# Router scores as 512-column products, turned afterwards, and late scatters ahead of the first tiles' answers

## The chip, the core and the metric

The kernel runs on one core of a Trainium2 chip. The metric is the time of one execution on the device in microseconds (us); lower is better. A core has TensorE (PE, the matrix products; its weight loads are listed as PEld), VectorE (DVE), ScalarE (ACT), GpSimd (POOL), and SyncE (SP), which only issues DMA transfers. Each engine works through its own instructions in order, and semaphores make one engine wait for another. POOL also issues the indirect DMAs: scatters, whose target rows come from a list of indices.

## The reference

A transformer block on 8 sequences of 512 tokens with 128 features: attention with 16 heads, then a mixture of 8 experts. What matters here is the second half. From each token come 8 router scores, the two best experts are chosen, and the token's output is their weighted sum. The reference computes all experts and masks; the weights of all but two are zero.

```python
score = jax.nn.relu(xf @ rw1 + rb1) @ rw2 + rb2          # 512 hidden values, 8 scores
_, topi = jax.lax.top_k(score, 2)
mask = zeros(score.shape, bool).at[arange(T)[:, None], topi].set(True)
gate = jax.nn.softmax(jnp.where(mask, score, -inf), axis=-1)
for e in range(8):
    h = jax.nn.relu(xf @ W1[e] + b1[e])
    out = out + gate[:, e:e + 1] * (h @ W2[e] + b2[e])
```

## The kernel before

The first 800 us are attention; the change doesn't touch them. `mix_experts` has two stages.

**Routing** goes over the sequences b = 0 to 7 in steps s = 2 to 10, with several sequences in work at once: step s measures sequence s, splits sequence s - 1, and computes the scores of sequence b = s - 2. Each engine has its own loop over s, and the order of the calls in that loop is the order of its work.

- TensorE (L1396 ff.): turn the attention's result of sequence s (`turn_acc`), turn the rows of b (`turn_rows`), the hidden products of the router (`route_hidden`, 12 products of 512 columns: each of 4 blocks in three split parts), turn sequence s - 1 (`ln_turn`), count places (`position`), then `route_scores`: for 4 blocks of 128 tokens, 4 products each, with the hidden values stationary and 8 columns of weights moving. The result is 128 tokens x 8 scores in a bank of PSUM.
- VectorE (L1301 ff.): `add_and_measure`, `ln_rows` (the normalised rows), `find_slots` for a group of sequences whose places are counted, `ln_split`, `copy_scores` (adds the bias rb2, which lies on all 128 partitions), `whole_tiles` once, and at the end of a group `pick`, the choice of two experts in some 16 small steps. Groups are the sequences 0-1, 2-3, 4, 5-6 and 7 (`PICKS`).
- POOL (L1098 ff.): `ln_rstd` of sequence b (a power), with scatters between: 4, 6 and 6 of them ahead of the powers of sequences 5, 6 and 7, then 24 more. A scatter writes 128 records (token, weight, row number) to their `slots` in DRAM. Each of the 8 sequences has 8 scatters. The first 40 (sequences 0 to 4, "early") must land before the first tile is loaded; the 24 of sequences 5 to 7 are "late".

**Tiles**: 39 tiles of 256 records, each of one expert. The first 13 (`FULL_TILES`) are filled by early sequences alone; tile 13 and all after it need the late scatters too. TensorE at step i turns tile i, makes the hidden values of tile i - 1 and the answers of tile i - 2. ScalarE rounds the hidden values to the split type (`r_hi`) and VectorE makes the rest (`r_lo`), both needed for the answers; from tile 13 on the rounding of each tile's second half is POOL's (L1114). VectorE adds bias and weight into `answer`, and POOL scatters the two halves of an answer to DRAM (L1121), which frees the buffer. At POOL's step i come the rounding of tile i - 1, both answers of tile i - 3, then 2 late scatters (4 at steps 1 and 2) until the 24 are sent. SP loads a tile's weights four tiles ahead and its records up to `IN` = 8 tiles ahead, after the answer in that buffer has been sent; at i = 13 it waits for all late scatters. `OUT` = 4 buffers hold answers.

When all answers have landed, they are loaded back and added to the rows: the tail, some 25 us.

Of the kernel before, what the change touches and what calls it, by code (L numbers as in the profile page):

```python
# [10 lines left out]
U32 = mybir.dt.uint32  # L11
# [7 lines left out]
E, F = 8, 512  # L19
# [77 lines left out]
def build(nc, x, W_K, W_Q, W_V, W_O, rw1, rb1, rw2, rb2, W1, b1, W2, b2, c, wmod, out):  # L97
# [9 lines left out]
    with ExitStack() as whole:  # L107
        def sb(name, shape, dt=F32):
# [11 lines left out]
            rw2=sb("rw2_sb", [P, FT, E]), rb1=sb("rb1_sb", [P, FT]), rb2=sb("rb2_sb", [P, E]),  # L120
# [96 lines left out]
def prepare(nc, dram, keep):  # L217
    ident, mod, aw, mask = keep["ident"], keep["mod"], keep["aw"], keep["mask"]
    with ExitStack() as part:
# [41 lines left out]
        def _(sp):  # L261
            with nc.allow_non_contiguous_dma("rows of weights and biases"):
# [10 lines left out]
                sp.dma_start(keep["rb2"][:], dram["rb2"].unsqueeze(0).to_broadcast([P, E])).then_inc(r_loaded, 16)  # L273
# [632 lines left out]
def mix_experts(nc, dram, keep):  # L906
    hT, acc, x, ident = (keep[n] for n in ("hT", "acc", "x", "ident"))
    with ExitStack() as part:
# [10 lines left out]
        IN, W1S, OUT = 8, 4, 4  # L919
# [31 lines left out]
        with ExitStack() as early:  # L951
            def routing(name, shape, dt=F32):
                return early.enter_context(nc.sbuf_tensor(name, shape, dt))

            relu = [routing(f"relu{q}", [P, FT, S]) for q in (1, 0)][::-1]

# [18 lines left out]
        scored, score_ready = sem("scored2"), sem("score_ready")  # L975
# [15 lines left out]

        PER_STEP = [4, 6, 6]

        COUNTED = [[hi for lo, hi in PICKS].index(EARLY), len(PICKS) - 1]
# [69 lines left out]
        def _(pool):  # L1064
# [44 lines left out]
            for i in range(1, N + 3):  # L1109
# [5 lines left out]
                m = i - 3  # L1115
                if 0 <= m < N:
                    for j in range(HALVES):
                        pool.wait_ge(t_answer, m * HALVES + j + 1)
                        row = picked_up[m % IN][:, j, AT_ROW:AT_ROW + 1].bitcast(U32)

                        nc.gpsimd.indirect_dma_start(out=dram["answers"], out_offset=bass.IndirectOffsetOnAxis(ap=row, axis=0),  # L1121
                                                     in_=answer[m % OUT][:, j, :], in_offset=None, bounds_check=CHOICES * TOKENS - 1,
                                                     oob_is_err=False).then_inc(answered[m % OUT], 16)
                scatters(4 if i < 3 else 2)
# [58 lines left out]
        def _(vec):  # L1183
            def copy_scores(b):
                vec.wait_ge(scored, b + 1)
                nc.vector.tensor_tensor(score[:, tiles_of(b), :], ps_score[:, 0:NT * E].rearrange("p (t e) -> p t e", t=NT),
                                        keep["rb2"][:].unsqueeze(1).to_broadcast([P, NT, E]), ALU.add).then_inc(score_ready, 1)
# [112 lines left out]
            for s in range(LAG, B + LAG + 1):  # L1300
# [4 lines left out]
                if g is not None:  # L1305
                    find_slots(g)
# [159 lines left out]
```

## Time and profile before

| | us |
|---|---|
| median of 3 runs | 1092.79 (1092.77 to 1093.52) |
| the profiled execution | 1091.63 |
| its span, first to last instruction | 1089.8 |
| attention and preparation | to 800 |
| routing, until the last early scatter | 800 to 889.3 |
| tiles 0 to 12 | 893.9 to 943 |
| no tile in TensorE | 943 to 959 |
| tiles 13 to 38 | 959 to 1062 |
| answers back and output | to 1089.8 |

Over the span TensorE is busy 91%, VectorE 81%, ScalarE 75%, POOL 49%. These shares say little, because attention is most of the span and has another limit; what the change can do has to be read from the stretch after 800 us, and there from the wait that ends last. In a profile, the line of a group is where the instruction is written; "<-" after an idle time names what the engine waited for.

### The profile page before, as it was taken

Reading aid. Unit: us, or ns where it says so; the run is one execution under the profiler, and the core shown is the slowest. Engines: PE = TensorE matmul, PEld = TensorE weight load, DVE = VectorE, ACT = ScalarE, POOL = GpSimd, SP = SyncE. Lnnn points to the kernel's source line nnn. Section 1 sums busy time; section 2 is a strip of 40 time slices with the busy share of each in tenths; the row PEclk is TensorE's granted clock in tenths of the full one; section 3 lists DMA queues with packets and bytes.
Section 4 is the critical chain, followed back from the end, with each engine's and each line's share of the span. In section 5 each row is a group of like instructions: output and inputs, shape, how many; then the busy total and the mean of one; then the engine's idle time right before and its main releaser. Section 6 shows DMA issues by size and latency. Waiting matters only on the chain. (4 is left out here: it accounts for less than half of the span.)

```text
span 1089.8 us, 27178 instructions
## 1 busy us (share of the span) xinstructions
PE 993.1 (91%) x6744; PEld 926.9 (85%) x6744; DVE 879.9 (81%) x2560; ACT 818.4 (75%) x2060; POOL 538.0 (49%) x834
## 2 busy tenths in 40 slices
PE   3599999999999999999999999999989959679980
PEld 3379999999999999999999999999968859679980
DVE  5878998989989989889899898998856637557775
ACT  2578888888888888888888888888854518668870
POOL 4234444444544444544445444454424674768881
PEclk9689999999999999999999999999997858989995
DMA  8164544554445545445454454544360139578836
GB/s 180 55 170 126 139 141 119 145 161 129 132 130 139 155 117 153 121 128 169 128 138 141 116 146 143 146 134 111 83 193 21 62 99 279 177 246 276 247 110 231
DMA packets 121566, 159.01 MB, mean 146 GB/s; under 512 B 19835, under 2 KB 75022, under 8 KB 121520
## 3 DMA queue, kind: packets, MB, share of 16 engines
q1 hardware_dynamic: 113712, 147.91, 48.0%
q0 software_dynamic: 4544, 8.47, 2.2%
q10 hardware_dynamic: 3264, 2.10, 0.7%
q8 instruction: 19, 0.31, 0.1%
q14 instruction: 27, 0.22, 0.1%
HBM read 46.26 MB, written 39.13 MB: 78 GB/s over the span
## 5 line engine op out<-in xcount | busy, mean ns | idle before, releaser
L628 POOL TENSOR_SCALAR probs<-probs,inv_sum 128x512 f32<-128x512 f32 (+3 forms) x512 | 266.4, 533 | 394.7 <-DVE inv_sum L751 394.7
L708 ACT ACTIVATE probs<-probs,neg_max 128x512 f32<-128x512 f32 (+3 forms) x512 | 285.2, 567 | 5.3 <-DVE neg_max L766 3.7
L747 DVE TENSOR_TENSOR pt_lo<-ps_probsT,pt_hi 128x896 fp32r<-128x896 f32 (+1 forms) x256 | 207.7, 822 | 63.2 <-ACT pt_hi L687 59.7
L766 DVE CUSTOM_DVE_ANT_0 probs<-ps_scores,mask 128x512 f32<-128x512 f32 (+3 forms) x512 | 238.0, 484 | 12.7 <-PE ps_scores L840 6.2
L687 ACT ACTIVATE pt_hi<-ps_probsT 128x896 fp32r<-128x896 f32 (+1 forms) x256 | 166.6, 703 | 104.9 <-PE ps_probsT L862 104.9
L92 PE MATMUL ps_out<-pt_hi,v_hi 128*128 128x256 f32 (+2 forms) x512 | 166.6, 325 | 2.3 <-DVE pt_lo L747 2.2
L93 PE MATMUL ps_out<-pt_lo,v_hi 128*128 128x256 f32 (+2 forms) x512 | 165.8, 324 | 0.0
L94 PE MATMUL ps_out<-pt_hi,v_lo 128*128 128x256 f32 (+2 forms) x512 | 165.8, 324 | 0.0
L839 PE MATMUL ps_scores<-k_twice,q_both 128*128 128x256 f32 (+2 forms) x512 | 163.6, 331 | 1.5 <-DMA k_pad<-k_lo 1.2
L862 PE MATMUL ps_probsT<-ident,probs 128*128 128x128 f32 x1280 | 160.8, 272 | 0.5 <-POOL probs L628 0.5
L840 PE MATMUL ps_scores<-k_pad,q_both 128*128 128x256 f32 (+2 forms) x512 | 161.1, 325 | 0.0
L862 PEld LDWEIGHTS ps_probsT<-ident,probs 128*128 128x128 f32 x1280 | 143.9, 140 | 2.0 <-POOL probs L628 0.8
L839 PEld LDWEIGHTS ps_scores<-k_twice,q_both 128*128 128x128 f32 x512 | 97.4, 190 | 10.6 <-issue 1.4
L1121 POOL DMA_INDIRECT answers<-answer,tile_in x78 | 89.0, 1140 | 34.8 <-issue 17.5
L840 PEld LDWEIGHTS ps_scores<-k_pad,q_both 128*128 128x128 f32 x512 | 97.1, 190 | 8.8
L92 PEld LDWEIGHTS ps_out<-pt_hi,v_hi 128*128 128x128 f32 x512 | 96.4, 188 | 9.3 <-DVE pt_lo L747 3.4
L708 ACT ACTIVATION_READ_ACCUMULATOR probs<-probs,neg_max 128x1 f32 x512 | 103.5, 202 | 0.0
L94 PEld LDWEIGHTS ps_out<-pt_hi,v_lo 128*128 128x128 f32 x512 | 96.5, 188 | 5.9
L93 PEld LDWEIGHTS ps_out<-pt_lo,v_hi 128*128 128x128 f32 x512 | 96.2, 188 | 5.6
L737 DVE TENSOR_TENSOR q_both<-ps_proj,q_both 64x512 fp32r<-64x512 f32 x128 | 88.1, 688 | 4.6 <-ACT q_both L674 0.6
L741 DVE TENSOR_TENSOR v_lo<-ps_proj,v_hi 128x512 fp32r<-128x512 f32 x128 | 82.1, 683 | 0.0
L1343 DVE TENSOR_TENSOR hT<-tile_relu,hT 128x512 fp32r<-128x512 f32 x78 | 53.8, 692 | 33.6 <-POOL hT L1114 18.9
(204 smaller groups left out, 2275.2 us busy)
## 6 DMA issues: line engine op xcount, KB each, us to landing
k_twice<-k_hi SPq DMA_DIRECT2D x256, 128.0 KB, 2.4
hT<-split_weights SPq DMA_DIRECT2D x39, 512.0 KB
slots<-empty_records SPq DMA_DIRECT2D x32, 520.0 KB, 3.2
w_in<-aw SPq DMA_DIRECT2D x64, 256.0 KB, 2.6
k_pad<-k_lo SPq DMA_DIRECT2D x128, 128.0 KB, 2.4
split_weights<-weight_split SPq DMA_DIRECT2D x32, 256.0 KB, 2.5
tile_in<-slots SPq DMA_DIRECT2D x39, 130.0 KB, 4.0
h_in<-hT SPq DMA_DIRECT2D x8, 512.0 KB, 3.0
```

Of the source, the lines that this page charges most:

```text
L92: nc.tensor.matmul(out, lhs_hi, rhs_hi, start=start, stop=False)
L93: nc.tensor.matmul(out, lhs_hi, rhs_lo, start=False, stop=False)
L94: return nc.tensor.matmul(out, lhs_lo, rhs_hi, start=False, stop=stop)
L628: nc.gpsimd.tensor_scalar(probs[u][:, at], probs[u][:, at], inv_sum[:, u, k:k + 1], 1.0, ALU.mult, ALU.mult).then_inc(normed, 1)
L687: nc.scalar.activation(pt_hi[:, a:b], ps_pt[:, a:b], ACT.Copy).then_inc(pt_hi_done, 1)
L708: nc.scalar.activation(probs[u][:, s_cols(qt)], probs[u][:, s_cols(qt)], ACT.Exp, bias=neg_max[:, u, k:k + 1], scale=-1.0, accum_out=row_s ...
L747: nc.vector.tensor_tensor(pt_lo[:, a:b], ps_pt[:, a:b], f32(pt_hi[:, a:b]), ALU.subtract).then_inc(pt_lo_done, 1)
L766: nc.vector.tensor_tensor_reduce(probs[u][:, s_cols(qt)], ps_s[k % 2][:, 0:WIDTH[qt]], mask[:, S - WIDTH[qt]:S], -SM_SCALE, HUGE, ALU.add, ...
L839: nc.tensor.matmul(ps_s[k % 2][:, 0:cols], q_both[s][:, u, at], k_twice[s][:, u, 0:cols], start=True, stop=False)
L840: nc.tensor.matmul(ps_s[k % 2][:, 0:cols], q_both[s][:, u, at], k_pad[s][:, u, 0:cols], start=False, stop=True).then_inc(scored, 1)
L862: done = nc.tensor.transpose(ps_pt[:, at:at + P], probs[u][:, S_OFF[qt] + j * P:S_OFF[qt] + (j + 1) * P], ident[:])
L1121: nc.gpsimd.indirect_dma_start(out=dram["answers"], out_offset=bass.IndirectOffsetOnAxis(ap=row, axis=0), in_=answer[m % OUT][:, j, :], in ...
```

## The change

Three things are changed.

The scores are made the other way round. `route_scores` now has the router's weights stationary (8 columns) and all 512 tokens of the hidden values moving: 4 products, each of which waits only for its own block of hidden values. The result is 8 x 512, transposed; VectorE adds the bias, now one value per partition, into `scoresT` (`bias_scores`); TensorE turns it in four pieces to 128 x 8 (`turn_scores`, in a corner of the bank of `position`); VectorE copies that to `score` (`copy_scores`). `turn_scores` of sequence b - 1 stands in TensorE's next step, between `turn_rows` and `route_hidden`. `position` moves behind `route_scores`, and on VectorE `find_slots` moves behind `ln_split` and `bias_scores`.

On POOL, up to step 10 a step sends its two late scatters first and then one answer instead of two; steps 11 to 13 send three answers each; after that odd steps send three and even steps two, as long as answers are there.

`IN` grows from 8 to 12 and `OUT` from 4 to 8.

```diff
-        IN, W1S, OUT = 8, 4, 4
+        IN, W1S, OUT = 12, 4, 8
+        LATE_SLACK = 3
+        SCORE_AT = BIG * E
 # POOL, tiles
-            for i in range(1, N + 3):
+            for i in range(1, N + 6):
...
-                m = i - 3
-                if 0 <= m < N:
-                    for j in range(HALVES):
-                        pool.wait_ge(t_answer, m * HALVES + j + 1)
...
-                scatters(4 if i < 3 else 2)
+                if i <= FULL_TILES - LATE_SLACK:
+                    scatters(4 if i < 3 else 2)
+                put = 1 if i <= FULL_TILES - LATE_SLACK else 3 if i <= FULL_TILES or i % 2 or i > N else 2
+                for m, j in pending(i)[:put]:
+                    pool.wait_ge(t_answer, m * HALVES + j + 1)
...
 # VectorE, routing
+            def bias_scores(b):
+                vec.wait_ge(scored, b + 1)
+                wait(vec, score_turned, b)
+                nc.vector.tensor_scalar(scoresT[:], ps_score[0:E, :], keep["rb2"][:, 0:1], None, ALU.add).then_inc(scoreT_ready, 1)
             def copy_scores(b):
-                vec.wait_ge(scored, b + 1)
-                nc.vector.tensor_tensor(score[:, tiles_of(b), :], ps_score[:, 0:NT * E].rearrange("p (t e) -> p t e", t=NT),
-                                        keep["rb2"][:].unsqueeze(1).to_broadcast([P, NT, E]), ALU.add).then_inc(score_ready, 1)
+                vec.wait_ge(score_turned, b + 1)
+                nc.vector.tensor_copy(score[:, tiles_of(b), :],
+                                      ps_place[:, SCORE_AT:SCORE_AT + NT * E].rearrange("p (t e) -> p t e", t=NT)).then_inc(score_ready, 1)
...
-                if g is not None:
-                    find_slots(g)
                 if 0 <= s - 1 < B:
                     ln_split(vec, keep, ln, s - 1)
                 if s - LAG < B:
-                    copy_scores(s - LAG)
+                    bias_scores(s - LAG)
+                if g is not None:
+                    find_slots(g)
                 if g == COUNTED[0]:
                     whole_tiles()
+                if s - LAG < B:
+                    copy_scores(s - LAG)
 # TensorE, routing
             def route_scores(b):
-                wait(pe, score_ready, b)
-                pe.wait_ge(rectified, b * FT + FT)
-                for t in range(NT):
-                    for f in range(FT):
-                        last = nc.tensor.matmul(ps_score[:, t * E:(t + 1) * E], relu[b % 2][:, f, t * P:(t + 1) * P], keep["rw2"][:, f, :],
-                                                start=(f == 0), stop=(f == FT - 1))
+                wait(pe, scoreT_ready, b)
+                for f in range(FT):
+                    pe.wait_ge(rectified, b * FT + (f + 1))
+                    last = nc.tensor.matmul(ps_score[0:E, :], keep["rw2"][:, f, :], relu[b % 2][:, f, :], start=(f == 0),
+                                            stop=(f == FT - 1))
                 last.then_inc(scored, 1)
+            def turn_scores(b):
+                pe.wait_ge(scoreT_ready, b + 1)
+                wait(pe, score_ready, b)
+                wait(pe, place_read, sum(hi <= b for lo, hi in PICKS))
+                for t in range(NT):
+                    at = SCORE_AT + t * E
+                    last = nc.tensor.transpose(ps_place[:, at:at + E], scoresT[:, t * P:(t + 1) * P], ident[0:E, 0:E])
+                last.then_inc(score_turned, 1)
...
 # preparation: the router's last bias
-                sp.dma_start(keep["rb2"][:], dram["rb2"].unsqueeze(0).to_broadcast([P, E])).then_inc(r_loaded, 16)
+                sp.dma_start(keep["rb2"][:], dram["rb2"].rearrange("(e a) -> e a", a=1)).then_inc(r_loaded, 16)
```

On POOL, from the last power of the routing to the first roundings. `ln_rstd` is a power, `slots` a scatter of records, `answers` an answer's scatter, `hT<-tile_relu` a rounding. Before:

```order
L176 TENSOR_TENSOR ln_rstd<-ln_var,ln_power 128x4
L1076 DMA slots<-records,slot 33024x130 x32
L1121 DMA answers<-answer,tile_in 8192x128 x2
L1076 DMA slots<-records,slot 33024x130 x2
...
L1121 DMA answers<-answer,tile_in 8192x128 x6
L1114 CAST hT<-tile_relu 128x512
L1121 DMA answers<-answer,tile_in 8192x128 x2
```

Between the x32 and the x6 the pair of rows x2 and x2 comes eight times. In the changed kernel, at the same place:

```order
L176 TENSOR_TENSOR ln_rstd<-ln_var,ln_power 128x4
L1081 DMA slots<-records,slot 33024x130 x34
L1133 DMA answers<-answer,tile_in 8192x128
L1081 DMA slots<-records,slot 33024x130 x2
...
L1133 DMA answers<-answer,tile_in 8192x128 x10
L1125 CAST hT<-tile_relu 128x512
L1133 DMA answers<-answer,tile_in 8192x128 x2
L1125 CAST hT<-tile_relu 128x512
L1133 DMA answers<-answer,tile_in 8192x128 x3
```

Two scatters more stand ahead of the first answer, the pair of one answer and two scatters comes seven times, then ten answers stand in a row; behind the roundings twos and threes alternate five times.

On TensorE, one step of the routing in which a group is counted (`ps_y` is the bank of the scores and of turned rows, `ps_turn` the bank of turned attention results, places and turned scores, `ps_h` the hidden products), as a difference:

```order
 L94 MATMUL ps_h<-hT,rw_split 128x512
 L193 MATMUL ps_y<-ident,ln_rows 128x128 x4
-L1392 MATMUL ps_turn<-running,ones 128x64
-L1393 MATMUL ps_turn<-taken,below 128x64
-L1375 MATMUL ps_y<-rw_sb,relu 128x8 x16
+L1393 MATMUL ps_y<-relu,rw_sb 8x512 x4
+L1420 MATMUL ps_turn<-running,ones 128x64
+L1421 MATMUL ps_turn<-taken,below 128x64
 L452 MATMUL ps_turn<-ident,gated_acc 128x128 x4
-L1382 MATMUL ps_y<-ident,ln_cols 128x128 x4
+L1409 MATMUL ps_y<-ident,ln_cols 128x128 x4
+L1403 MATMUL ps_turn<-ident,scoresT 128x8 x4
```

The places now come behind the scores, and the turning of the scores stands ahead of the next hidden products.

On VectorE, the step in which the first group's slots are found, before (`place` to `records` is `find_slots`, `hT<-ln_cols` the splitting):

```order
L184 TENSOR_SCALAR ln_rows<-x_rows,ln_mean,ln_rstd 128x128 x4
L1238 TENSOR_TENSOR place<-ps_turn,first_slot 128x64
...
L1251 TENSOR_TENSOR records<-gap_exp,records 128x8
L212 TENSOR_TENSOR hT<-ln_cols,hT 128x512
L1186 TENSOR_TENSOR score<-ps_y,rb_sb 128x32
```

and in the changed kernel:

```order
L184 TENSOR_SCALAR ln_rows<-x_rows,ln_mean,ln_rstd 128x128 x4
L212 TENSOR_TENSOR hT<-ln_cols,hT 128x512
L1199 TENSOR_SCALAR scoresT<-ps_y,rb_sb 8x512
L1255 TENSOR_TENSOR place<-ps_turn,first_slot 128x64
...
L1268 TENSOR_TENSOR records<-gap_exp,records 128x8
L1203 COPY score<-ps_turn 128x32
```

The splitting and the new addition of the bias stand ahead of the finding of slots, the copy of the scores behind it.

## Rows read from the trace of the kernel before

**Rows 1.** Busy time by stretch: us, busy (count) per engine, granted clock, DMA share, GB/s.

```profile
943.00:960.00 17.00, 3.71 (x28) 3.51 (x28) 2.65 (x7) 3.30 (x9) 12.97 (x13) 0.71 0.28 88
960.00:1057.50 97.50, 97.28 (x805) 96.80 (x804) 73.77 (x187) 80.97 (x216) 76.81 (x78) 0.98 0.78 239
```

**Rows 2.** The chain that ended last, in time: start, us, what.

```profile
953.65 2.29 DMA slots<-records,slot
...
956.77 2.19 DMA tile_in<-slots
...
1057.48 0.66 POOL hT L1114
```

**Rows 3.** POOL in order of time, tiles: start, us, operation, [idle before <- releaser].

```profile
912.20 1.45 POOL L1121 DMA_INDIRECT answers<-answer,tile_in  x1 [12.80 <-DVE answer L1335]
...
962.13 0.98 POOL L1121 DMA_INDIRECT answers<-answer,tile_in  x1 [2.36 <-DVE answer L1335]
...
968.21 0.61 POOL L1114 CAST hT<-tile_relu 128x512 fp32r<-128x512 f32 x1 [3.82 <-ACT tile_relu L1175]
...
970.71 0.97 POOL L1121 DMA_INDIRECT answers<-answer,tile_in  x1 [0.30 <-issue]
971.75 0.61 POOL L1114 CAST hT<-tile_relu 128x512 fp32r<-128x512 f32 x1
```

**Rows 4.** Who waited for whom, 965 to 1056: us in total, times, longest.

```profile
POOL hT L1114 <- ACT tile_relu L1175: 4.6, 3, 3.8
```

**Rows 5.** POOL in order of time, routing.

```profile
818.72 0.21 POOL L1107 COPY biases<-b_sb 128x32 f32<-128x32 f32 x1 [13.46 <-DMA biases<-in_L_ffn_b]
...
832.00 1.40 POOL L1076 DMA_INDIRECT slots<-records,slot  x1 [3.13 <-DVE records L1251]
...
859.03 1.09 POOL L1076 DMA_INDIRECT slots<-records,slot  x1 [0.20 <-issue]
...
888.35 0.95 POOL L1076 DMA_INDIRECT slots<-records,slot  x1 [0.30 <-issue]
```

**Rows 6.** TensorE in order of time: the turns of tiles 12 and 14.

```profile
941.95 0.44 PE L1418 MATMUL ps_turn<-ident,tile_in 128*128 128x128 f32 x2 [0.41 <-DMA tile_in<-slots]
...
964.69 0.39 PE L1418 MATMUL ps_turn<-ident,tile_in 128*128 128x128 f32 x2
```

**Rows 7.** TensorE: line L414 (ns min/median/max, first and last start), then hidden products in time.

```profile
L414 PE MATMUL prep_bank<-woT,wv_sb x32: 272/272/373, 26.0 to 29.6; 64*128 64x128 f32 x32
...
835.06 0.40 PE L94 MATMUL ps_h<-hT,rw_split 128*128 128x512 f32 x1
835.30 0.39 PE L92 MATMUL ps_h<-hT,rw_split 128*128 128x512 f32 x1
...
865.19 0.63 PE L92 MATMUL ps_h<-hT,rw_split 128*128 128x512 f32 x1
865.62 0.63 PE L93 MATMUL ps_h<-hT,rw_split 128*128 128x512 f32 x1
```

**Rows 8.** Lines L737 and L391 (ns min/median/max), then VectorE in time, routing.

```profile
L737 DVE TENSOR_TENSOR q_both<-ps_proj,q_both x128: 683/688/696, 52.5 to 777.1; 64x512 fp32r<-64x512 f32 x128
L391 PE MATMUL prep_bank<-ident,silu x1: 240/240/240, 7.4 to 7.4; 8*128 8x8 f32 x1
821.58 0.18 DVE L1186 TENSOR_TENSOR score<-ps_y,rb_sb 128x32 f32<-128x32 f32 x1
...
838.31 1.28 DVE L184 TENSOR_SCALAR ln_rows<-x_rows,ln_mean,ln_rstd 128x128 f32<-128x128 f32 x4 [3.45 <-POOL ln_rstd L176]
839.34 0.68 DVE L212 TENSOR_TENSOR hT<-ln_cols,hT 128x512 fp32r<-128x512 f32 x1
...
841.00 0.22 DVE L1211 TENSOR_REDUCE best<-score 128x8 f32<-128x64 f32 x1
```

**Rows 9.** Busy time by stretch, routing; the columns as in rows 1.

```profile
820.00:823.00 3.00, 3.00 (x13) 2.87 (x14) 2.83 (x11) 0.55 (x2) 0.00 (x0) 0.50 0.00 0
830.00:834.00 4.00, 3.67 (x17) 2.98 (x17) 3.76 (x17) 1.09 (x2) 1.70 (x2) 0.58 0.02 6
```

More of the change, by code:

```diff
@@ L119, in build @@
             rw1=sb("rw1_split", [P, 2, F], F32R),
-            rw2=sb("rw2_sb", [P, FT, E]), rb1=sb("rb1_sb", [P, FT]), rb2=sb("rb2_sb", [P, E]),
+            rw2=sb("rw2_sb", [P, FT, E]), rb1=sb("rb1_sb", [P, FT]), rb2=sb("rb2_sb", [E, 1]),
             b1=sb("b1_sb", [P, E, FT]),
@@ L955, in mix_experts @@
             relu = [routing(f"relu{q}", [P, FT, S]) for q in (1, 0)][::-1]
+            scoresT = routing("scoresT", [E, S])
         def over_sequence(b):
@@ L974, in mix_experts @@
         hidden, rectified = sem("hidden"), sem("rectified")
-        scored, score_ready = sem("scored2"), sem("score_ready")
+        scored, scoreT_ready, score_turned, score_ready = (
+            sem(n) for n in ("scored2", "scoreT_ready", "score_turned", "score_ready"))
         consts, step_done, gap_ready, exp_ready = (sem(n) for n in ("consts", "step_done", "gap_ready", "exp_ready"))
@@ L1108, in _, with pending @@
             scatters(CHOICES * EARLY * NT - sum(PER_STEP))
-            for i in range(1, N + 3):
+            written = []
+            def pending(i):
+                return [(m, j) for m in range(min(N, i - 2)) for j in range(HALVES)][len(written):]
+            for i in range(1, N + 6):
                 m = i - 1
@@ L1114, in _ @@
                     nc.gpsimd.tensor_copy(r_hi[m % 2][:, 2:FT, :], t_relu[m % 2][:, 2:FT, :]).then_inc(t_rhi[1], 1)
-                m = i - 3
-                if 0 <= m < N:
-                    for j in range(HALVES):
-                        pool.wait_ge(t_answer, m * HALVES + j + 1)
[L1119 to L1123, printed above, removed]
-                scatters(4 if i < 3 else 2)
+                if i <= FULL_TILES - LATE_SLACK:
[3 more added lines that the diff above has]
+                    pool.wait_ge(t_answer, m * HALVES + j + 1)
+                    row = picked_up[m % IN][:, j, AT_ROW:AT_ROW + 1].bitcast(U32)
+                    nc.gpsimd.indirect_dma_start(out=dram["answers"], out_offset=bass.IndirectOffsetOnAxis(ap=row, axis=0),
+                                                 in_=answer[m % OUT][:, j, :], in_offset=None, bounds_check=CHOICES * TOKENS - 1,
+                                                 oob_is_err=False).then_inc(answered[m % OUT], 16)
+                    written.append((m, j))
         @block.scalar
@@ L1388, in position @@
                 wait(pe, place_read, g)
+                wait(pe, score_ready, min(B, PICKS[g][1]))
                 if g in COUNTED:
@@ L1400, in _ @@
                     turn_rows(b)
+                if 0 <= b - 1 < B:
+                    turn_scores(b - 1)
+                if b < B:
                     route_hidden(b)
@@ L1404, in _ @@
                     ln_turn(nc, pe, keep, ln, s - 1, [ps_ln])
+                if b < B:
+                    route_scores(b)
                 if group_ending(s - 3) is not None:
                     position(group_ending(s - 3))
-                if b < B:
-                    route_scores(b)
             pe.wait_ge(rows_copied, CHOICES * B)
```

2 lines of the change are left out of this document (1 added, 1 removed).

## The prediction

> **What bounds the kernel now.** I read the page first, then stretches of the span, then the chain of work in time and single engines in order.
>
> The table of stretches [rows 1] shows where TensorE is not the bound. From 960.0 to 1057.5 it is busy 97.3 of 97.5 us, but from 943.0 to 960.0 only 3.7 of 17.0. That hole is a wait for data. The chain [rows 2] names it: the last scatter of the late sequences starts on POOL at 953.65, then SP may issue the load of tile 13 (956.77), which lands 2.19 us later. The scatter is late because POOL's queue mixes two scatters with two answers per tile.
>
> POOL itself [rows 3] is the second thing to see. Its first answer starts at 912.20, after 12.80 us in which it had nothing to do. From there it is back to back until it waits 2.36 us ahead of 962.13 and 3.82 us ahead of 968.21. After that it repeats a rounding of a tile's second half, then two answers, every 3.54 us (968.21 to 971.75), without idle: all waits of POOL for ScalarE between 965 and 1056 are 4.6 us, of which 3.8 is that first one [rows 4]. TensorE's pace is the same 3.55 us. So POOL and TensorE both bound the last 26 tiles.
>
> Before the tiles, the routing steps end with POOL too. Its 40 early scatters run from 832.00; the last 24 are without a gap from 859.03 to 889.30 [rows 5]. Tile 0 cannot be loaded before the last of them lands.
>
> **The change, part by part.** I make the sum against the profiled execution (1091.63 us, span 1089.8). The median of the runs is 1092.79, 1.16 higher, and I carry the difference over.
>
> *The order of scatters and answers on POOL.* From 912.20 to the last rounding at 1057.48 [rows 2, 3] POOL has 88 scatters and answers (16 and 72) that stay the same, except that two scatters go ahead of the first answer, into the idle 12.80 us: 2 x 1.27 us (0.97 and 0.30 between, the last row of [rows 3]) = 2.5. Since POOL is never idle elsewhere, what it can win is what it idles: 2.36 + 3.82 + (4.6 - 3.8) = 7.0. Together 9.5 us.
>
> The wait that is removed has a successor. Of these 36 lie between 912.20 and 959.77 (962.13 less the wait), so one takes 1.32 us. In the new order the last late scatter is the 21st: 912.2 + 20 x 1.32 = 938.6, landed after 2.29 at 940.9, load issued 0.8 later (956.77 less 953.65 and 2.29), landed 2.2 after that as now, when the DMA queues stood idle, and by an estimate of mine up to twice as late when they don't: 943.9 to 946.1. TensorE would want tile 13 at 941.95 + 3.55 = 945.5 [rows 6]: 0 to 0.6 late. Next are the roundings. POOL sends 31 operations before the first: 912.2 + 31 x 1.32 = 953.1. Tile 13's rounding is wanted 3.5 us after tile 14's turn (968.21 less 964.69), so at 945.5 + 3.55 + 3.5 = 952.6, or 0.6 later. POOL idles there 0 to 0.1 anew; with 1.27 instead of 1.32 for an operation it gets there 1.5 earlier and idles up to 1.3. I take 9.5 - 0.5 = 9.0 (8.2 to 9.5).
>
> From then on POOL is late, not TensorE: five of the ten steps after it send three answers, 1.27 more each, 6.3 us in all, and TensorE waits for the rounded halves. So of the 16 us that tile 14 moves forward only 9 are left at the end. Larger buffers (8 answers, 12 tiles) cost nothing: they only relax waits of VectorE and SP.
>
> *The scores.* Sixteen products of 8 columns become four of 512. The trace has no such product. The 128-column product in the same type takes (29.6 - 26.0)/31 = 0.116 us a record, thus 2 x 4 x 0.116 = 0.93 for 512 columns and 3.7 a sequence; a 512-column record of the split type takes 0.24 [rows 7], giving 1.9. I take 3.7, the same type; at 1.9 nothing would change, since VectorE comes last, as follows.
>
> What is added lies on VectorE's chain, which starts from a fixed point: POOL's copy of the biases waits for a load until 818.72 [rows 5]. Prices: adding the bias to 8x512, 0.69 (64x512 from PSUM) down to 0.18 (the old 128x32); four turns, 0.24 + 3 x 0.116 = 0.6, with two handovers 0.7, at TensorE's lower clock 1.2, one alone 0.24 to 0.34 [rows 7, 8]. Step by step [rows 5, 8]:
> - sequence 1's scores: 0.69 + 0.7 lie before the picking, whose first step else is unchanged: +1.4.
> - next step: the new order puts the splitting of a sequence (0.68) and the bias (0.69) ahead of finding the slots, which now comes directly after the rows: +1.4, together 2.8. First scatter at 834.8 instead of 832.00.
> - POOL's next power stands behind four scatters and moves by the same 2.8, so the rows at 838.31 come at 841.1; then 1.03 + 0.68 + 0.69 + 0.7 + 0.2 until the picking, 844.4 against 841.00: +3.4 (now the picking waits for TensorE's scores, and that wait is cover).
> - one more bias ahead of the next picking (its turns lie under the finding of slots): +0.7, together 4.1.
>
> POOL's last power therefore comes 4.1 later, and the 24 scatters behind it have no gap to absorb it. By the lower prices it is +1.3, by the higher +5.2. No gain is possible, because the start is fixed and everything new is added to VectorE.
>
> *The clock.* TensorE's lower level shows in the hidden products: 0.43 us a record against 0.24 [rows 7], 12 of them a sequence, +2.3. At the higher level sequence 2's scores would be done at 823.0 (821.58 + 0.69 + 0.7) + 2.8 + 0.5 + 3.7 + 0.3 = 830.3 and VectorE wants them about 832.0 (834.8 less 2.8, my estimate for the bias and for finding the slots): 1.7 of cover. The new order has a wait of TensorE between the scores and the next hidden products. In the trace of before the lower level comes after the scores as well: 0.50 granted from 820 to 823, 0.58 from 830 to 834 [rows 9], which is all or most of the time at 1.2 GHz. Low hidden products cost 2.3 - 1.7 = 0.6 a step beyond the cover, 0 to 1.8 in the three steps that count (sequences 2, 3, 4). I take 1.0.
> The Trainium skill (TensorE: Matmul & The Clock Gate, Part 4: PE-mode transpose) says that transposes don't count as busy time for the clock. The new order puts a third block of transposes into that stretch; by that rule all three steps would run their hidden products low, 1.8 instead of 1.0, and the sum below would be 1089.7. Both stretches of [rows 9] begin with two blocks of transposes and are low, which agrees.
>
> *At nothing:* the bias of 8 numbers is loaded as one column instead of a broadcast, with other loads of the preparation ahead of it and behind it that the same wait covers. The steps after POOL's last power, with `whole_tiles` now ahead of the copy of scores, run beside its 24 scatters, 30 us; late scatters want slots only after those, and tile 0 comes later still. If that cover were gone, as in rival 1, the delay of VectorE's last step would count too.
>
> *Sum:* -9.0 + 4.1 + 1.0 = -3.9. Profiled 1087.7, median 1088.9.
>
> **The rivals.**
> 1. *The products run low for a whole step.* For: the level falls in this part already. Against: within 3 us of hidden products it is back, 0.24 a record at 835.06 [rows 7]. Both hidden products and scores low in one step: 2.3 + (3.7 x 0.43/0.24 - 3.7) - 1.7 = 2.3 + 2.9 - 1.7 = 3.5. One such step: -3.9 + 3.5 - 0.3 (its share of the 1.0) = -0.7, 1092.1, no measurable change. Two: +2.5, 1095.3; three: +5.7, 1098.5. It decides from the second step on: the routing then loses more than the 9.0 that the tiles win, and the kernel is slower.
> 2. *POOL's extra answers are hidden.* Then the tiles win what tile 14 does, 968.21 - 952.6 = 15.6: 1092.79 - 15.6 + 5.1 = 1082.3. For: POOL has short waits for ScalarE even now (0.8). Against: it is back to back at 3.54 us, and 4.81 with a third answer can't fit in 3.55.
> 3. *The change doesn't do what it says:* the late scatters end no earlier, since their slots or rows come too late. Then only the 5.1 remains, 1097.9. Against: eight of them were sent before POOL's 12.80 us of idleness.
>
> **How the numbers follow.** A measurement can tell 0.2% (2.2 us) from no change. Forecast: 0.65, of which 0.05 within 0.2%. One low step: 0.14. Two or three: 0.12. Hidden answers: 0.06. No move of the scatters: 0.03. So faster 0.60 + 0.06 = 0.66, same 0.05 + 0.14 = 0.19, slower 0.15. The forecast's own bounds are -9.5 + 1.3 = -8.2 (1084.6) to -8.2 + 5.2 + 1.8 = -1.2 (1091.6). The range takes these in, and of the rival of low steps the first and what lies between one and two: 1084.6 to 1094.0; it leaves out some 0.2.
>
> **What would show it.** First scatter near 834.8; last early one ending near 894; the new bias addition at 0.69 on VectorE and about 1.5 us between its start and the picking. The hole before tile 13 gone or under 2 us; then roundings on POOL alternately 3.5 and 4.8 us apart for ten tiles, TensorE waiting for VectorE behind them, and the last rounding near 1053.6 (1057.48 - 9.0 + 5.1). Wrong would be: a granted clock of 0.5 through the scores (rival 1), roundings 3.55 apart throughout (rival 2), a hole before tile 13 as long as before (rival 3).

## The result, and the profile after

| | us |
|---|---|
| before, median of 4 runs beside the changed kernel | 1093.15 (1092.77 to 1094.74) |
| after, median of 4 runs | 1085.96 (1085.16 to 1087.42) |
| ratio | 0.9933, interval 0.9916 to 0.995 |
| the profiled execution after (its span) | 1087.42 (1085.7) |

The kernel is 7.2 us faster; the forecast was 3.9 us less, 1088.9, so the time lies inside the range and 2.9 us below the forecast. Of the runs further down, one of 12 of `e2` (1655.51 us) and one of 12 of `e7` (5457.55 us) were in a far slower state; they are in the medians and left out of the ratios. The profiled executions differ by less than the medians (1091.63 and 1087.42, 4.2 us), because the profile of before is one of the quicker executions of its kernel and that of after the slowest of four. That matters below.

The stretches that answer to [rows 1] and [rows 9], after (us; busy and count of TensorE, its weight loads, VectorE, ScalarE, POOL; granted clock; DMA share; GB/s):

```profile
823.00:828.00 5.00, 5.00 (x14) 3.83 (x13) 4.55 (x21) 2.14 (x4) 0.00 (x0) 0.50 0.01 3
...
830.00:837.00 7.00, 7.00 (x36) 4.37 (x34) 6.01 (x27) 4.04 (x8) 1.74 (x2) 1.00 0.03 10
837.00:850.00 13.00, 11.47 (x48) 5.33 (x46) 7.95 (x34) 8.47 (x15) 9.36 (x10) 1.00 0.14 46
...
943.00:960.00 17.00, 14.12 (x116) 13.51 (x116) 10.98 (x28) 13.04 (x34) 12.43 (x13) 1.00 0.78 233
960.00:1053.50 93.50, 89.00 (x740) 87.68 (x739) 67.50 (x173) 74.03 (x198) 78.45 (x80) 1.00 0.74 225
```

The hole of [rows 1] is nearly filled: TensorE is busy 14.1 of 17.0 us where it was 3.7. Behind it TensorE is no longer always busy (89.0 of 93.5 us, before 97.3 of 97.5): something else sets the pace there. In the routing the lower of the two levels (0.50, 1.2 GHz) still shows from 823 to 828 us, under the hidden products of sequence 2; from 830 to 850 it is the higher one throughout, where [rows 9] had 0.58 from 830 to 834. Only the part up to 837 us is found again where the same kernel ran once more (`e11`); from there on that profile has

```profile
837.00:850.00 13.00, 11.43 (x41) 6.01 (x40) 8.13 (x34) 6.97 (x12) 9.20 (x10) 0.87 0.13 41
```

The chain that ended last, in time, after, answering to [rows 2] (start, us, what):

```profile
940.64 1.26 POOL slots L1081
...
942.20 1.07 POOL slots L1081
943.63 1.25 issue
944.87 0.98 POOL answers L1133
...
955.72 0.98 POOL answers L1133
956.70 1.33 issue
958.06 0.53 POOL hT L1125
```

Before, the chain left POOL at the last late scatter and went through two transfers. Now it stays in POOL's queue: scatters, ten answers, a gap of 1.33 us, the first rounding.

POOL in order of time, answering to [rows 3] and [rows 5] (start, us, operation, idle before and what ended it):

```profile
818.22 0.21 POOL L1112 COPY biases<-b_sb 128x32 f32<-128x32 f32 x1 [13.39 <-DMA biases<-in_L_ffn_b]
...
834.96 1.24 POOL L1081 DMA_INDIRECT slots<-records,slot  x1 [5.15 <-DVE records L1268]
...
862.93 1.09 POOL L1081 DMA_INDIRECT slots<-records,slot  x1 [0.20 <-issue]
...
892.15 0.95 POOL L1081 DMA_INDIRECT slots<-records,slot  x1 [0.30 <-issue]
...
915.19 1.44 POOL L1133 DMA_INDIRECT answers<-answer,tile_in  x1 [9.47 <-DVE answer L1354]
...
958.06 0.61 POOL L1125 CAST hT<-tile_relu 128x512 fp32r<-128x512 f32 x1 [1.36 <-ACT tile_relu L1187]
...
962.37 0.61 POOL L1125 CAST hT<-tile_relu 128x512 fp32r<-128x512 f32 x1 [0.78 <-ACT tile_relu L1187]
...
967.09 0.63 POOL L1125 CAST hT<-tile_relu 128x512 fp32r<-128x512 f32 x1
...
970.57 0.63 POOL L1125 CAST hT<-tile_relu 128x512 fp32r<-128x512 f32 x1
...
1053.09 0.64 POOL L1125 CAST hT<-tile_relu 128x512 fp32r<-128x512 f32 x1
...
1060.72 0.97 POOL L1133 DMA_INDIRECT answers<-answer,tile_in  x1 [0.30 <-issue]
```

Read it from both ends. In the tiles, from the first answer to the last rounding, POOL needs 1053.09 - 915.19 = 137.9 us, before 1057.48 - 912.20 = 145.3: a gain of 7.4. In the routing the first scatter is 3.0 us later and the 40th, which lets tile 0 be loaded, 3.8 (892.15 against 888.35). From the last answer (1060.72) to the end of the span are 25.0 us; before it was 24.7 (from 1065.12). So the end follows the last answer.

### The profile page after: what moved, and what is told of

Same layout as the page of the kernel before. It is cut to its first block and busy times, and to the rows that moved or that the text cites. A ratio compares the mean times of both kernels' runs of the same rounds, so it can differ in the third digit from the quotient of the medians.

```text
span 1085.7 us, 26878 instructions
## 1 busy us (share of the span) xinstructions
PE 985.4 (91%) x6584; PEld 894.9 (82%) x6584; DVE 885.0 (82%) x2568; ACT 818.1 (75%) x2060; POOL 537.6 (50%) x834
## 5 line engine op out<-in xcount | busy, mean ns | idle before, releaser
L839 PEld LDWEIGHTS ps_scores<-k_twice,q_both 128*128 128x128 f32 x512 | 97.5, 190 | 9.9 <-issue 0.8
L840 PEld LDWEIGHTS ps_scores<-k_pad,q_both 128*128 128x128 f32 x512 | 97.3, 190 | 8.9
L737 DVE TENSOR_TENSOR q_both<-ps_proj,q_both 64x512 fp32r<-64x512 f32 x128 | 88.2, 689 | 4.6 <-ACT q_both L674 0.6
```

Of the source, the lines that this page charges most:

```text
L839: nc.tensor.matmul(ps_s[k % 2][:, 0:cols], q_both[s][:, u, at], k_twice[s][:, u, 0:cols], start=True, stop=False)
L840: nc.tensor.matmul(ps_s[k % 2][:, 0:cols], q_both[s][:, u, at], k_pad[s][:, u, 0:cols], start=False, stop=True).then_inc(scored, 1)
```

## The experiments

The theory behind the forecast has two opposed terms: the new order on POOL wins some 9 us in the tiles, the new scores lose 4 to 5 in the routing. Ratios are to the kernel before, run on the same chip beside each; its medians there were 1092.52 us (`e1`, `e2`, `e4`, `e7`), 1092.85 (`e3`, `e5`, `e6`, `e8`) and 1093.36 (`e9` to `e11`).

**One part at a time.** `e1` takes from the diff POOL's new order and the buffers, and leaves the scores as before. 

> The kernel before with GpSimd's new order and the larger buffers alone; the scores as before. Theory (two opposed terms: the tiles win, the routing loses): the routing stands where it stood before (first answer at 912.2 us, not 915.2), the tiles keep their win, the last rounding comes some 8 us earlier than before (about 1049.3 instead of 1057.5), and the time is about 1084 us, a ratio of 0.990 to 0.993, one to four us below the changed kernel. Rival A (the new scores gain, or cost nothing, because the clock stays high in the routing): no better than the changed kernel, 1086 to 1089 us, and worse than it if the scores gain. Rival B (the extra answers are hidden): 16 us off, about 1077 us.

`e2` takes the scores alone. 

> The kernel before with the new scores alone; GpSimd's order and the buffers as before. Theory: slower than before by the routing term, 3.8 to 4.5 us, about 1097 us (ratio 1.0035 to 1.004): the first scatter comes at about 835.0 instead of 832.0, the last early scatter ends 3.8 us later, and everything behind keeps that shift. Rival A (the scores gain or cost nothing): 1090 to 1093.5 us. The granted clock of 840 to 880 us tells besides whether it is the scores that keep it (0.91, against 0.83 and 0.66 before).

`e7` takes the buffers alone:

```diff
-        IN, W1S, OUT = 8, 4, 4
+        IN, W1S, OUT = 12, 4, 8
```

> The kernel before with 12 input and 8 answer buffers in place of 8 and 4, nothing else. Theory (the tiles wait for the late scatters, and then keep one pace): no change, within 0.5 us of the kernel before; SyncE still stops at the first tile that needs all late scatters. Rival C (the larger buffers are what lets the tiles run, and the order of the scatters matters little): 3 us or more faster.

And the changed kernel itself once more. 

> The changed kernel once more, beside the kernel before in more runs. Theory: 6 to 8 us below the kernel before, as at first (ratio 0.9916 to 0.995); its profile shows the last early scatter about 88 us after GpSimd's power of the third sequence (at about 803.5 us), against 84.4 to 86.9 us in the kernels with the old scores. If the first execution was an odd one, the routing's cost is nearer to 2 us than to 3.8.

| | us | ratio | interval |
|---|---|---|---|
| `e1`, order and buffers | 1085.36 | 0.9931 | 0.9909 to 0.9952 |
| `e2`, scores | 1094.4 | 1.001 | 0.9997 to 1.0023 |
| `e7`, buffers | 1093.14 | 1.0001 | 0.9986 to 1.0017 |
| `e11`, the changed kernel | 1086.49 | 0.9942 | 0.9927 to 0.9957 |

The buffers by themselves do nothing that can be told (rival C falls). The order on POOL, with them, brings the whole gain, 7.5 us (0.0069 x 1092.5); no run has the order without the larger buffers, so whether it needs them stays open. The scores cost about 1 us: 1.1 in `e2`, 0.2 and 1.2 in the changed kernel's two results against `e1`; each of these intervals alone would allow zero. They gain nothing and cost little: the truth is nearer to rival A than to the theory, whose 4 to 5 us in the routing are refuted (`e2` expected about 1097 us), but `e2` lies above rival A's 1093.5 as well. `e1` is 0.6 us below the changed kernel, where one to four were expected.

Where the rest of the 4 us went needs more than two traces, since executions of one kernel differ. The eleven kernels whose routing differs in the scores alone can be lined up at POOL's power of sequence 2 (the third it makes, at 803.94 us in the trace of before), from which I take the start of the 40th scatter, and from there TensorE's turn of tile 3:

| profiled kernel | scores | power of sequence 2 to 40th scatter, us | 40th scatter to the turn of tile 3 |
|---|---|---|---|
| before | old | 84.4 | 21.0 |
| `e1` | old | 85.8 | 21.4 |
| `e5` | old | 86.3 | 21.3 |
| `e7` | old | 86.9 | 19.9 |
| `e9` | old | 85.2 | 21.7 |
| mean | old | 85.7 | 21.1 |
| after | new | 88.6 | 20.2 |
| `e2`, `e3`, `e6`, `e10`, `e11` | new | 87.6, 87.8, 87.8, 88.0, 87.9 | 19.8, 19.7, 19.7, 20.8, 19.8 |
| mean | new | 88.0 | 20.0 |

With the new scores the routing is 2.2 us longer and the first tiles 1.1 shorter: 1.1 net, as the times say. The profile of before happens to be the quickest of the five old ones and that of after the slowest of the six new ones; between these two the routing differs by 4.2.

What goes with the differences among the old ones is TensorE's clock. The stretch 830 to 837 us, first of before, then of `e7`:

```profile
830.00:837.00 7.00, 6.26 (x29) 4.89 (x29) 4.55 (x23) 3.97 (x7) 4.09 (x4) 0.76 0.09 29
```

```profile
830.00:837.00 7.00, 7.00 (x27) 6.30 (x28) 3.76 (x18) 2.47 (x4) 5.07 (x5) 0.55 0.12 38
```

A granted clock of 0.76 here goes with 10.0 to 10.7 us between POOL's powers of sequences 5 and 6 (before, `e1`, `e9`); 0.55 and 0.57 go with 12.5 and 12.1 (`e7`, `e5`). In all six kernels of the table with the new scores this stretch is at 1.00 and that distance is 10.4. That it is the scores which do this, and not POOL's order, shows in `e1` (0.76) and `e2` (1.00); the stretch that `e2` was to settle besides, 840 to 880 us, says the same (0.87 in `e2` and 0.91 after, 0.74 both before and in `e1`). So the new scores make the routing longer and steadier. The chain of work that ended last shows why: in `e7` it stays on TensorE's products from 820.69 to 842.26 us, but for 0.9 us with ScalarE, and in `e11` it lies on VectorE and POOL from 829 to 849, but for 0.4 us of turned scores.

**Inside the routing.** `e4` puts the finding of slots back to its old place, on TensorE and VectorE:

```diff
+                if g is not None:
+                    find_slots(g)
                 if 0 <= s - 1 < B:
                     ln_split(vec, keep, ln, s - 1)
                 if s - LAG < B:
                     bias_scores(s - LAG)
-                if g is not None:
-                    find_slots(g)
...
+                if group_ending(s - 3) is not None:
+                    position(group_ending(s - 3))
                 if b < B:
                     route_scores(b)
-                if group_ending(s - 3) is not None:
-                    position(group_ending(s - 3))
```

> The changed kernel with the placing of slots back in its old place: ahead of the row splitting and the bias addition on VectorE, ahead of the score products on TensorE. Theory (VectorE's chain sets the routing; the splitting, 0.68 us, and the bias addition, 0.73 us, stand ahead of the first scatter): the first scatter comes 1.4 us earlier, at about 833.5, and the time falls by 1.0 to 1.5 us to about 1084.7. Rival (the scatters wait for the last pickings, which the placing now delays in its turn): the first scatter comes earlier and the last early one does not, and the time stays within 0.3 us of the changed kernel or rises by up to 1 us.

Measured 1085.94 us, ratio 0.9937 (0.9917 to 0.9956), the changed kernel's. POOL in `e4`, the first and the 40th scatter:

```profile
832.36 1.40 POOL L1081 DMA_INDIRECT slots<-records,slot  x1 [3.13 <-DVE records L1268]
...
891.06 0.96 POOL L1081 DMA_INDIRECT slots<-records,slot  x1 [0.31 <-issue]
```

From the power of sequence 2 (803.07) the first scatter comes after 29.3 us instead of a mean of 30.7, the 1.4 of the prediction to the tenth, and the 40th after 88.0, not earlier at all. The rival is right: what the first scatter wins is lost behind it. At POOL's power of sequence 5 `e4` is still 1.3 us ahead of the mean, at that of sequence 7 no longer (57.5 us after that of sequence 2 in both); that it is the pickings which lose it wasn't tried by itself. The price of a step on VectorE isn't the price at the end of the chain.

`e8` has ScalarE add the bias, behind the rectifying, in place of VectorE:

```diff
+                    act.wait_ge(scored, b + 1)
+                    wait(act, score_turned, b)
+                    nc.scalar.activation(scoresT[:], ps_score[0:E, :], ACT.Identity,
+                                         bias=keep["rb2"][:, 0:1]).then_inc(scoreT_ready, 1)
 # VectorE
-                if s - LAG < B:
-                    bias_scores(s - LAG)
```

> The changed kernel with the bias of the scores added by ScalarE, as its own instruction behind the rectifying, in place of VectorE's 8x512 addition of 0.73 us. Theory (VectorE's chain sets the routing, and the addition stands in it twice up to the first scatter): the first scatter comes 0.7 to 1.5 us earlier (about 833.5 to 834.3), and the time falls by as much, to about 1084.7. Rival (ScalarE's wait for the products delays its next modulating and rounding, on which VectorE's splitting waits in its turn): no gain, or up to 2 us slower.

Measured 1092.13 us, ratio 0.9988 (0.9977 to 1.0): nearly the whole gain is gone, three times what the rival allowed, and the first scatter comes at 836.21 us, not at 833.5 to 834.3. VectorE's splitting, 820 to 890 us, in `e8` and then in the changed kernel (busy us, mean ns, idle before):

```profile
L212 DVE TENSOR_TENSOR hT<-ln_cols,hT 128x512 fp32r<-128x512 f32 x6 | 4.2, 694 | 11.3 <-ACT hT L207 11.3
```

```profile
L212 DVE TENSOR_TENSOR hT<-ln_cols,hT 128x512 fp32r<-128x512 f32 x6 | 4.1, 687 | 2.7 <-ACT hT L207 2.7
```

ScalarE stands waiting for the score products (25.8 us in eight waits between 805 and 892 us), and its modulating and rounding of the next sequence stand behind that wait; VectorE's wait for them grows from 2.7 to 11.3 us. A shorter VectorE, bought with a wait on ScalarE, was a loss here.

**The tiles.** `e3` takes from POOL the rounding in the ten steps that catch up answers (13 to 22) and gives it to ScalarE:

```diff
-                        if f == 1 or f == 3 and m < FULL_TILES:
+                        if f == 1 or f == 3 and m < FULL_TILES + 10:
 # POOL
-                if m < N and m >= FULL_TILES:
+                if m < N and m >= FULL_TILES + 10:
```

> The changed kernel, but ScalarE rounds both halves of tiles 13 to 22 too (GpSimd's rounding starts at tile 23), so that the ten steps in which GpSimd catches up its answers have no rounding of its own. Theory (in those steps GpSimd sets the pace: 4.76 and 3.48 us in turn, a mean of 4.12, against 3.55 of TensorE): the pace of these ten tiles falls to about 3.6 us, the last rounding comes 4 to 6 us earlier, and the time is about 1081 us. Rival B (the catching up is hidden behind something else, or ScalarE becomes the bound at a pace above 4): within 1 us of the changed kernel, 1085 to 1087 us.

`e5` is the same with the old scores. 

> The three findings together: the old scores, GpSimd's new order and larger buffers, and ScalarE rounding both halves of tiles 13 to 22. Theory: the routing's 3.8 us and the catching up's 4 to 6 us are both won back, about 1077 to 1079 us, a ratio of 0.985 to 0.987, faster than both kernels. Rival: one of the two is hidden behind the other (TensorE's products, busy 89.0 of 93.5 us at the tiles, set the end): 1081 to 1083 us.

`e3` takes 1082.97 us, ratio 0.9909 (0.9891 to 0.9927), `e5` 1082.12, ratio 0.9901 (0.9884 to 0.9918). POOL's steps of three answers did hold the tiles (rival B falls), but what they cost is 3 us (first answer to last rounding 134.3 us in `e3`, 137.9 in the changed kernel and 137.3 in `e11`), not 4 to 6: TensorE, next in line, had only 4.5 us of idleness to give. `e5` lands where its rival put it (1081 to 1083), not at the theory's 1077 to 1079. The old scores bring 0.9 more, again about 1 us.

`e6` leaves the extra answers to the end:

```diff
-                put = 1 if i <= FULL_TILES - LATE_SLACK else 3 if i <= FULL_TILES or i % 2 or i > N else 2
+                put = 1 if i <= FULL_TILES - LATE_SLACK else 3 if i <= FULL_TILES or i > N else 2
```

> The changed kernel without the steps of three answers: from tile 14 on two answers a step, and the five that stand over are sent at the very end. Theory (GpSimd is bound by the sum of its own work from the first answer to the last, wherever the extra answers stand): the last rounding comes 5 to 6 us earlier, but five more answers of 1.28 us follow it, and the time is within 1 us of the changed kernel. Rival D (the alternating steps of 3.48 and 4.76 us themselves cost, since the engines wait in the long ones): 4 us or more faster. Rival E (the answers at the end stand bare and nothing is won before): slower by up to 6 us.

Measured 1089.08 us, ratio 0.9968 (0.9954 to 0.9982), some 3 us worse than the changed kernel. The last rounding and the last answer of `e6`:

```profile
1047.23 0.63 POOL L1125 CAST hT<-tile_relu 128x512 fp32r<-128x512 f32 x1
...
1061.18 0.97 POOL L1133 DMA_INDIRECT answers<-answer,tile_in  x1 [0.30 <-issue]
```

From its first answer (914.22) the last rounding comes after 133.0 us, 4.3 to 4.9 sooner, but eleven answers follow it instead of six, 6.3 us more. Rival D falls; rival E has the sign, but something was won ahead of the bare answers. The theory's "within 1 us" was missed by about two: the profile shows 1.4 to 2.0 us more from the first to the last answer (147.0 against 145.5 and 144.9), the ratios 2.8 to 3.8. POOL's sum decides only while POOL is the bound; with two answers a step TensorE was (busy 86.5 of 87.0 us from 960 to 1047), and the answers put off stand bare. The remaining one to two us are not explained.

**Late scatters without waiting for answers.** `e9` (old scores) and `e10` (new ones) send all 24 late scatters in one go, then two answers a step:

```diff
+            scatters(len(todo))
             written = []
...
-                if i <= FULL_TILES - LATE_SLACK:
-                    scatters(4 if i < 3 else 2)
-                put = 1 if i <= FULL_TILES - LATE_SLACK else 3 if i <= FULL_TILES or i % 2 or i > N else 2
+                put = 2
```

> The old scores and the larger buffers; GpSimd sends all 24 late scatters at once behind the early ones, waits for no answer among them, and then sends two answers a step. In the changed kernel it stands idle 9.5 us between the eighth late scatter (904.8 us) and the first answer (915.2), and the last late scatter starts at 942.2. Theory (the late scatters' end is set by the answers that they queue behind, and GpSimd's own work from the first answer on is what bounds the tiles): the last late scatter starts at about 889.6 + 24 x 1.27 = 920, SyncE's stop at tile 13 and the steps of three answers go, the tiles keep 3.57 us, the last rounding comes at about 913.9 + 39.4 + 89.3 = 1042.6 us, and the time is 1076 to 1078 us. Rival F (the scatters at 893 to 923 us take DMA time from the weights and records of the first tiles, whose transfers keep the DMA engines 0.92 busy then): the first tiles come later by what is won, 1082 to 1086 us.

> The same order of GpSimd with the new scores. Theory: the tiles win the same, and the routing costs what it cost in the changed kernel against its version with the old scores (0 to 2 us): 1076 to 1080 us. If the scores' cost is hidden behind the late scatters, or made up by a higher clock in the first tiles, the two kernels are equal within 0.5 us; if it is the 3.8 us of the profiled execution, 1080 to 1082 us.

`e9` takes 1078.71 us (1074.96 to 1082.52), ratio 0.9872 (0.9851 to 0.9894); `e10` 1079.74 (1079.0 to 1079.92), ratio 0.9879 (0.9861 to 0.9898). The second lies in its theory's range, the first 0.7 us above its own. Both are faster than either kernel of this case, by 14 us against before and by 7 against the change. POOL in `e9`: the 40th scatter, the last late one, the first answer, the roundings of tiles 13, 14 and 38:

```profile
888.53 0.96 POOL L1079 DMA_INDIRECT slots<-records,slot  x1 [0.31 <-issue]
...
919.93 0.96 POOL L1079 DMA_INDIRECT slots<-records,slot  x1 [0.31 <-DVE answer L1344]
921.19 1.00 POOL L1130 DMA_INDIRECT answers<-answer,tile_in  x1 [0.30 <-issue]
...
952.96 0.61 POOL L1124 CAST hT<-tile_relu 128x512 fp32r<-128x512 f32 x1 [1.41 <-ACT tile_relu L1184]
...
956.42 0.63 POOL L1124 CAST hT<-tile_relu 128x512 fp32r<-128x512 f32 x1
...
1041.46 0.62 POOL L1124 CAST hT<-tile_relu 128x512 fp32r<-128x512 f32 x1
```

and the stretches, columns as above:

```profile
943.00:960.00 17.00, 17.00 (x145) 17.00 (x145) 13.58 (x35) 15.72 (x42) 12.24 (x13) 1.00 0.97 300
960.00:1041.50 81.50, 81.50 (x690) 81.39 (x688) 63.25 (x160) 68.58 (x183) 68.78 (x70) 1.00 0.75 229
```

The last late scatter starts at 919.9 us, where 920 was expected, 22 us before that of the changed kernel; POOL has caught up its answers when the first rounding comes; TensorE is busy from 943 us to the last rounding without a break, and the roundings are 3.5 us apart (88.50/25 = 3.54). Rival F holds for a small part at most: the turn of tile 3 comes 0.7 us later after the 40th scatter than in the mean of the other four kernels with the old scores (21.65 against 20.92, and one of these has 21.42), in `e10` 1.0 later (20.8 against 19.8). Against 14 us that is little. `e10` against `e9` shows the scores' cost once more: 0.8 to 1.0 us.

## Why the prediction came out as it did

The sign and the mechanism of the tiles were right, the net was too small, and both terms of the sum were too large.

- *The tiles, -9.0.* Measured: -7.4 in the profile (137.9 against 145.3 us), -7.5 by `e1`. The last late scatter was forecast at 938.6 us and came at 942.20; less the 3.0 by which the first answer moved that is 939.2. The steps with three answers came as told, alternately 4.7 and 3.5 us apart (962.37, 967.09, 970.57). The term that was mis-sized is POOL's new idle time, taken at 0.5: it is 1.36 + 0.78 = 2.1 us, and 9.5 - 2.1 = 7.4. It comes from tiles 13 to 15. SP's first transfers for tile 13 (its biases, then its records), before and after:

```profile
956.07 0.51 SPq L1038 DMA_DIRECT2D bias_in<-biases  x1
956.77 0.44 SPq L1039 DMA_DIRECT2D tile_in<-slots  x1
```

```profile
946.86 0.51 SPq L1043 DMA_DIRECT2D bias_in<-biases  x1
947.57 0.44 SPq L1044 DMA_DIRECT2D tile_in<-slots  x1
```

  SP goes on 4.7 us after the last scatter's start (942.20), where it was 2.4 before (953.65), so the load of tile 13's records is issued 5.4 after it instead of 3.1. The load itself is as quick as before (2.1 us from its issue to the turn, before 2.2): the prediction had allowed for a doubled load, and it was the scatter that took longer. The loads of tiles 14 and 15, issued at 950.49 and 954.09, then take 4.0 and 4.7 us to the turn. TensorE's turns of tiles 12 to 15 after the change, answering to [rows 6]:

```profile
944.70 0.38 PE L1449 MATMUL ps_turn<-ident,tile_in 128*128 128x128 f32 x2
949.70 0.44 PE L1449 MATMUL ps_turn<-ident,tile_in 128*128 128x128 f32 x2 [1.29 <-DMA tile_in<-slots]
954.50 0.44 PE L1449 MATMUL ps_turn<-ident,tile_in 128*128 128x128 f32 x2 [1.03 <-DMA tile_in<-slots]
958.81 0.44 PE L1449 MATMUL ps_turn<-ident,tile_in 128*128 128x128 f32 x2 [0.55 <-DMA tile_in<-slots]
```

  Three tiles in a row wait for their records, so tile 14 turns 9.8 us after tile 12 instead of the 7.1 of two tiles at the usual pace. The DMA engines were 0.78 busy in this stretch, 0.28 in [rows 1], which goes with the longer transfers; the prediction had allowed for it in one load only.
- *"From then on POOL is late, not TensorE".* Right, and shown by `e3`, which takes the roundings from POOL in these ten steps and wins 3 us; the extra answers were put at 6.3, of which TensorE's own idleness (4.5 us) is what could be won. The wait that answers to [rows 4] now points the other way; 965 to 1052 us, us in total, times, longest:

```profile
DVE hT L1362 <- POOL hT L1125: 23.3, 23, 2.0
...
PE ps_y L1472 <- DVE hT L1362: 4.3, 5, 0.9
```

  VectorE waits for POOL at each tile, and TensorE behind it in five.
- *The scores, +4.1.* Its steps came as priced. The bias addition was put at 0.69 us and takes 0.73; four products were put at 3.7 and take 3.60; turned scores are there 0.5 us after the addition; the first scatter came 2.7 us later (30.7 against a mean of 28.0), forecast 2.8 (measured from the power of sequence 2, since the base shifts); the picking was forecast at 844.4 and came at 844.20, from a base 0.5 us earlier (818.22 against 818.72). VectorE after the change, answering to [rows 8]:

```profile
842.14 0.69 DVE L212 TENSOR_TENSOR hT<-ln_cols,hT 128x512 fp32r<-128x512 f32 x1
842.74 0.73 DVE L1199 TENSOR_SCALAR scoresT<-ps_y,rb_sb 8x512 f32<-8x512 f32 x1
843.98 0.19 DVE L1203 COPY score<-ps_turn 128x32 f32<-128x32 f32 x1 [0.50 <-PE ps_turn L1403]
844.20 0.22 DVE L1228 TENSOR_REDUCE best<-score 128x8 f32<-128x64 f32 x1
```

  What failed is the base, the step "+3.4 (now the picking waits for TensorE's scores, and that wait is cover)". It set the new chain against one execution of the old, in which TensorE was quick: the scores copied just ahead of that picking are there 36.8 us after the power of sequence 2 in before, 37.3 to 39.1 in the four other kernels with the old scores, and 40.5 after the change (39.5 to 39.8 in the five others with the new ones). At the 40th scatter the mean of the new kernels is 3.6 us behind the profile of before (88.0 against 84.4), near the forecast, but only 2.2 behind the mean of the old. The sentence that no gain was possible left out that the old scores' chain gets longer when the clock is low there, as in `e5` and `e7`, and that this stretch stays high with the new ones.
- *The clock, +1.0.* The low products came, the cost hardly did. In all six profiles of the table with the new scores the hidden products of sequence 2 are low (0.43 us apart in at least eight of the twelve), those of sequence 3 high, and those of sequence 4 low for the most part in five (in `e11` from 843.21 to 846.57 us) and high in the profile of the changed kernel. So one or two of the three steps ran low. But ahead of the bias addition VectorE waits for sequence 2's scores only in the profile of the changed kernel, 0.68 us, about the 0.6 forecast for such a step, and not at all in the five others; and where sequence 4's are low, POOL's powers of sequences 5 and 6 are 10.4 us apart just as where they are high. The rule on transposes that the prediction cited from the Trainium skill (TensorE: Matmul & The Clock Gate, Part 4: PE-mode transpose) was worked out there to low hidden products in all three steps. The traces agree for sequence 2 and mostly for sequence 4, and not for sequence 3, which stands behind the same three blocks of transposes at a granted clock of 1.00 (830 to 837 us in all six).
- *A term that the prediction doesn't have.* With the new scores the first tiles come to the turn of tile 3 1.1 us sooner after the 40th scatter. In the 18 us that begin 5 us after that scatter's start the granted clock is 0.63 to 0.76 with the new scores and 0.55 to 0.64 with the old, and `e7`, which has the 0.64, is the quick one of the old (19.9). So the gain goes with the clock; that the one causes the other wasn't tried.
- *The rivals.* The low level for a whole step (rival 1) didn't come: hidden products did run low, but the score products behind sequence 2's took 3.60 us, as at the higher level. Hidden answers (rival 2) fall by the alternating roundings and by `e3`. The scatters do move (rival 3).

The forecast thus erred twice in opposite directions: 1.5 us too much gain, 4.0 us too much loss (5.1 forecast, 1.1 found). Of the 4.0, some 1.5 are the steps and the clock, 1.4 the base, and 1.1 what the first tiles get back. The loss is the error that counts; that the forecast came within 2.9 us of the result is partly luck, since the two errors offset each other.

## What to carry to other kernels

An in-order queue that mixes work others need early with work that waits for others should send the first kind whole, as long as the second has buffers to wait in (all runs with such an order had the larger ones): that was worth twice the change (`e9`). Price a stage against several executions where the profile shows an engine on two clock levels, since one profile can be its best or worst case. When work moves off a bound engine, look at what stands behind it on the engine that takes it (`e8`).

## What the runs showed that was not expected

With score products of 8 stationary and 512 moving columns TensorE's granted clock is 1.00 in a stretch (830 to 837 us) where it was 0.55 to 0.76 with the sixteen products of 8 moving columns; from 837 to 850 it is 0.87 in all five profiles with the old scores and in five of the six with the new. POOL's 24 scatters in a row kept their spacing of 1.26 to 1.62 us with the DMA engines 0.94 busy (`e9`, 893 to 923 us), and the tiles beside them came at most a microsecond later. The kernel before spread from 1089.75 to 1097.19 us in 23 runs on one chip, as much as the whole effect, so the part costing 1 us could only be told by four pairs that agree.
